# A two-stage ViT tower on one core: the second performer and the order of loading rewritten

## The chip, the cores and the metric

The program runs on one NeuronCore of a Trainium2 chip, in float32 throughout. The metric is the device time of one execution in microseconds. TensorE (PE), VectorE (DVE), ScalarE (ACT), GpSimd (POOL) and SyncE (SP, which here only issues transfers) each work through their own instruction list and meet at semaphores.

## The reference

The input is 64 images of 3 x 84 x 84. Two "performers" (linear attention with random features) follow each other, then two attention blocks on small token groups:

```python
def _performer(x, n1g, n1b, kqvw, kqvb, projw, projb, n2g, n2b, w1, b1, w2, b2, wrand):
    h = _ln(x, n1g, n1b)
    kqv = h @ kqvw + kqvb
    k, q, v = split(kqv)
    kp, qp = exp(wtx - |x|^2/2) / sqrt(m)          # of k and of q, m = 32 features
    D = einsum('btm,bm->bt', qp, sum(kp, 1))[..., None]
    kptv = einsum('btd,btm->bdm', v, kp)
    y = v + ((einsum('btm,bdm->btd', qp, kptv) / (D + 1e-8)) @ projw + projb)
    return y + gelu(_ln(y) @ w1 + b1) @ w2 + b2

t = unfold(x, 7, 4, 2);  t = performer(t, a1)      # 441 tokens of 147 numbers, out: 64 channels
t = unfold(t, 3, 2, 1);  t = performer(t, a2)      # 121 tokens of 576 numbers, out: 64 channels
t = unfold(t, 3, 2, 1) @ proj_w + proj_b           # 36 tokens of 192
h = t + attn(_ln(t));  h = h + ffn(_ln(h))         # top-k attention, then routed low-rank attention
```

`unfold` takes 3 x 3 windows with stride 2 from a padded 2D map. The second performer sees every image as a 21 x 21 map of 64 channels, cuts it into 11 x 11 windows of nine taps, and needs mean and variance over all 576 numbers of a window (the layer norm) beside the product with the 576 x 192 weights.

## The kernel before

The program has five stages one after the other: preparation of the weights, the first performer (`*_one`, 32 pairs of images), its MLP, the second performer (`*_performer`, 16 units of 4 images), its MLP (`*_mlp` both), and the attention blocks (22 groups).

**Start.** SP issues the constants `ident` and `blockmean`, then twelve loads for the first performer's weights (stage `one`, semaphore `one.w_in`), then twelve for the second's (`two`), and then image pairs from number 4 on, each once the pair four before it has landed. ACT's queue issues pairs 0 to 3 at once. A pair is three transfers (L377 to L379), 677 KB. `dve_prepare` and `pe_prepare` scale, centre and fold a weight set. Set one is prepared first, and `dve_set1` lays it out as `wa`, `wb`. Then `pe_one` runs from p = -6: `pe_streams1` (L1527) sums the squares and values of pair p+6 into 32-row groups of a PSUM bank, `pe_select1` (L1538) turns the sums of a batch of four pairs into columns, DVE makes a variance of them, POOL the power -1/2 (`pool_rstd1`, L485, 126 x 32 numbers). At p = 0 `pe_prepare(two)` and `dve_prepare(two)` stand in the lists, ahead of the first `pe_main1` (L1555 with contraction over 64 rows, L1559 over 128). `pe_one` and `act_one` begin only when set one is laid out (`w_set`).

**Second performer.** The maps lie in `y1_all` (`late`), two images to a map pair: image i in partitions 64i to 64i+63, padded to 23 x 23. A unit is two map pairs, 4 images. Per unit:

- `act_gather` and `dve_gather` (L661, L606) copy the nine taps of two images each into `xbuf`, 9 copies of 64 x 242 on either engine. Two taps are stacked in the 128 partitions, so the nine taps make five steps.
- `act_patches` squares all of `xbuf` (128 x 2420, L673), and `dve_taps` (L1144) adds the five steps up.
- `pe_main`: per image five matmuls of 121 tokens x 258 columns (L1514; column 257 is the mean) and one of a single column with the squares (L1516).
- `dve_var` and `pool_rstd`: four small DVE operations and one power on POOL, twice per unit; `dve_z` (L1134) scales the product by it and adds the bias.
- Then `act_squares`, `dve_xd`, `dve_arg`, `act_exp` make the features, `pe_kvq` (L1631, L1633), `act_kvq`, `pe_mp`, `act_mp`, `pe_y` (L1648) the attention, `dve_back` (L1174 to L1179) divides, `pool_residual` (L441) and `pool_back` (L449) add the residual.

The engines run a software pipeline of depth 3, in a loop with registers (`periods`), and all semaphores of the first performer (`k`) are moved on by SP at the change of stage. When the last unit's `y` is there, SP loads the weights of the attention blocks (12 transfers) while the second MLP runs.

## Time and profile before

| | us |
|---|---|
| median of 3 runs | 1297.43 (1296.57 to 1304.65) |
| profiled execution | 1295.99, its span 1294.1 |
| start, to about 69 | 69 |
| first performer and its join to the MLP, 69 to 383 | 314 |
| first MLP, to about 488 | 105 |
| second performer, 488 to about 731 | 243 |
| second MLP and loads, to about 783 | 52 |
| attention blocks | 511 |

The stage limits are read from the timeline. Over the span PE is busy 85% and DVE 72%, ACT 50% and POOL 35%. The profile records a float32 matmul as two instructions, so "x8" of a matmul line is four matmuls; records overlap where matmuls follow each other, so the length of a timeline row, not the mean of one record, tells what they take. Times are from the span's start.

### The profile page before, as it was taken

The numbers are of one execution on the slowest core, as the hardware profiler recorded it, in microseconds if no ns is written. First come the engines' busy times: TensorE is split into PE (matmuls) and PEld (weight loads), VectorE is DVE, ScalarE is ACT, GpSimd is POOL, SyncE is SP. The second block draws the span as 40 slices with busy tenths as digits, with TensorE's granted clock in tenths as the row PEclk, the third lists the DMA queues.
The fourth block names the chain that finished last, engine by engine and source line by source line (L and its number), as shares of the span: only waits on it lengthen the run. The fifth ranks groups of instructions, "written<-read, shape, count | busy, mean of one in ns | idle before, by whom it ended". The sixth has DMA issues, their size and how long they took to land.

```text
span 1294.1 us, 24170 instructions
## 1 busy us (share of the span) xinstructions
PE 1096.5 (85%) x7632; PEld 853.3 (66%) x7632; DVE 926.5 (72%) x4060; ACT 644.0 (50%) x1605; POOL 456.1 (35%) x411
## 2 busy tenths in 40 slices
PE   2699999999885995899999656799989898989975
PEld 1467777776663663666666335688878888888864
DVE  2266666766666975788888523779999898989972
ACT  0235444445334884565655335446655565556421
POOL 1113444324426761121122421234534444454422
PEclk9999999999886996999999686789999999999987
DMA  5322222220000000000000010000000000000000
GB/s 149 98 69 72 67 79 68 69 66 2 1 1 1 1 1 1 1 1 0 0 0 1 31 46 1 1 4 3 5 5 3 5 3 5 3 5 3 7 7 6
DMA packets 20853, 28.69 MB, mean 22 GB/s; under 512 B 3759, under 2 KB 20208, under 8 KB 20786
## 3 DMA queue, kind: packets, MB, share of 16 engines
q1 hardware_dynamic: 19114, 25.07, 6.7%
q10 hardware_dynamic: 1672, 2.77, 0.8%
q8 instruction: 37, 0.61, 0.2%
q14 instruction: 30, 0.25, 0.1%
HBM read 26.01 MB, written 1.82 MB: 22 GB/s over the span
## 4 chain that ended last, share of the span: by engine, by line
PE 30%; DVE 28%; issue 21%; POOL 8%; ACT 6%; SPq 3%; DMA 2%; ACTq 2%; POOLq 0%; DVEq 0%
DVE work L1033 6%; PE psum L1559 5%; DVE late L1383 4%; PE psum L1555 4%; PE psum L1790 3%; POOL late L563 3%; DVE work L1144 2%; DVE late L1371 2%; DVE late L1303 2%; PE psum L1678 2%; PE psum L1692 2%; DMA late<-in_x 2%; ACT late L661 2%; SPq L413 2%; PE psum L1585 2%
## 5 line engine op out<-in xcount | busy, mean ns | idle before, releaser
L1514 PE MATMUL psum<-a_wcat,work 128*121 128x258 f32 (+1 forms) x640 | 170.6, 404 | 30.4 <-DVE work L1144 30.4
L563 POOL TENSOR_TENSOR late<-late,kmask 96x648 f32<-96x648 f32 x88 | 117.3, 1344 | 156.4 <-ACT late L862 156.1
L1033 DVE SCALAR_TENSOR_TENSOR work<-psum,rstd,work 126x256 f32<-126x256 f32 x256 | 108.8, 479 | 81.1 <-PE psum L1559 81.1
L1514 PEld LDWEIGHTS psum<-a_wcat,work 128*121 128x121 f32 (+1 forms) x640 | 112.1, 189 | 70.6 <-issue 35.7
L1559 PE MATMUL psum<-work,late 128*126 128x256 f32 x512 | 130.7, 399 | 0.0
L692 ACT ACTIVATE work<-work 126x512 f32<-126x512 f32 x64 | 40.6, 634 | 156.0 <-DVE work L1033 156.0
L1559 PEld LDWEIGHTS psum<-work,late 128*126 128x126 f32 x512 | 93.4, 192 | 34.1 <-issue 22.6
L1790 PE MATMUL psum<-late 96*108 96x216 f32 x528 | 105.0, 348 | 0.0
L1790 PEld LDWEIGHTS psum<-late 96*108 96x108 f32 x528 | 90.9, 175 | 4.9
L469 POOL TENSOR_TENSOR y_mem<-work 126x512 f32<-126x512 f32 x32 | 40.6, 1270 | 149.5 <-DVE work L1066 149.5
L431 POOL TENSOR_TENSOR rstd<-var_eps,neg_half 121x2 f32<-121x2 f32 x32 | 22.6, 706 | 186.3 <-DVE var_eps L1123 186.3
L1383 DVE MATCH_REPLACE8 late<-late 108x36 f32<-108x36 f32 x528 | 87.8, 180 | 0.0
L506 POOL TENSOR_TENSOR rstd_m<-var_eps_m,neg_half 126x8 f32<-126x8 f32 (+1 forms) x40 | 74.6, 1866 | 28.4 <-DVE var_eps_m L1232 28.1
L1371 DVE MAX8 late<-late 108x8 f32<-108x36 f32 x792 | 83.3, 181 | 1.0
L1144 DVE TENSOR_REDUCE work<-work 128x484 f32<-128x2420 f32 x16 | 72.5, 4533 | 2.3 <-ACT work L673 2.3
L1555 PE MATMUL psum<-work,late 64*126 64x256 f32 x512 | 73.2, 406 | 0.5 <-DVE a_b1c L999 0.5
L661 ACT ACTIVATE late<-y_mem 64x108 f32 (+1 forms) x198 | 61.8, 312 | 17.3 <-DVE qscale L1278 14.5
L661 ACT ACTIVATE work<-late 64x242 f32 (+1 forms) x144 | 63.4, 440 | 13.2 <-PE psum L1516 10.8
L556 POOL TENSOR_TENSOR late<-late,neg_half 108x1 f32<-108x1 f32 x44 | 23.9, 543 | 128.1 <-DVE late L1295 128.0
L1758 PE MATMUL psum<-late,work 97*96 97x108 f32 x352 | 67.3, 274 | 1.3 <-ACT late L852 0.9
L1723 PE MATMUL psum<-y_mem,late 128*108 128x192 f32 (+1 forms) x220 | 49.0, 345 | 21.2 <-ACT late L661 21.2
L1759 PE MATMUL psum<-late,work 96*96 96x108 f32 x352 | 65.3, 268 | 0.0
(219 smaller groups left out, 2679.6 us busy)
## 6 DMA issues: line engine op xcount, KB each, us to landing
late<-in_x SPq DMA_DIRECT2D x28, 346.5 KB
late<-in_x SPq DMA_DIRECT2D x28, 220.5 KB
late<-in_x SPq DMA_DIRECT2D x28, 110.2 KB
out<-late SPq DMA_DIRECT2D x22, 81.0 KB
late<-in_x ACTq DMA_DIRECT2D x4, 346.5 KB
late<-in_x ACTq DMA_DIRECT2D x4, 220.5 KB
work<-in_wqkv SPq DMA_DIRECT2D x2, 436.5 KB
y_mem<-in_a_w SPq DMA_DIRECT2D x1, 480.0 KB
```

The source lines that it names most:

```text
L506: nc.gpsimd.tensor_tensor(rstd_m[par][0:st.nt, :], var_eps_m[par][0:st.nt, :], neg_half[0:st.nt, :], ALU.pow).then_inc(m["rstd"], 1)
L563: nc.gpsimd.tensor_tensor(fr.kx[:, half, :].rearrange("p (i h t) -> p i h t", i=GI, h=6), keys.broadcast_to([HALF, GI, 6, T3]), kept.broad ...
L661: return nc.scalar.activation(dst, src, ACT.Copy)
L1033: last = nc.vector.scalar_tensor_tensor(out=z1[p % 2][0:NT1, 2 * c + i, 0:NW], in0=psum[0:NT1, 2 * i + h, at:at + NW], scalar=rstd1[b % 2] ...
L1144: nc.vector.tensor_reduce(tapsum[par][:, 0:NCH * T2].rearrange("p (c t) -> p c t", c=NCH), xsqbuf.rearrange("p (c k t) -> p c t k", c=NCH, ...
L1371: last = nc.vector.max(out=top[i][:, hd, :], in_=src[:, hd, :])
L1383: last = nc.vector.match_replace(out=found_in[i + 1][:, hd, :], in_to_replace=top[i][:, hd, :], in_values=src[:, hd, :], imm_value=-HUGE)
L1514: last = nc.tensor.matmul(psum[0:st.nt, c, 0:columns], patches(st, xbuf[par], c, kk), st.wcat_all[0:rows, kk, 0:columns], start=(kk == 0), ...
L1555: nc.tensor.matmul(dst(i, c), x[rows, 2, NT1 * c:NT1 * c + NT1], wb[rows, :], start=(c % 2 == 0), stop=False, skip_group_check=True)
L1559: last = nc.tensor.matmul(dst(i, c), x[:, i, NT1 * c:NT1 * c + NT1], wa[:, :], start=False, stop=True, skip_group_check=True)
L1758: nc.tensor.matmul(dst, w_qkv[:, 0, cols], fr.hnT[:, 0, :], start=True, stop=False)
L1790: last = nc.tensor.matmul(psum[0:GT, fr.narrow, 216 * half:216 * half + 216], fr.qx[:, half, GT * i:GT * i + GT], fr.kx[:, half, 216 * i:2 ...
```

## The change

**Start.** All weights and constants are issued first: on SP twelve loads and `ident`, on ACT eleven loads and `blockmean`. Behind them SP issues pairs 1 and 3, ACT pairs 0 and 2. Both weight sets are prepared in one go ahead of everything else, and only then the streams of the first pair come on PE. `act_one` no longer waits for `w_set`.

On PE (start of the program; L1475 to L1501 are `pe_prepare`, L1527 the streams, L1555 and L1559 the first products) the kernel before has:

```order
L1527 MATMUL psum<-work 32x462 x2
L1527 MATMUL psum<-late,work 32x462 x2
L1475 MATMUL psum<-a_wcat,ones_sq 128x192 x5
L1479 MATMUL psum<-y_mem 128x192 x5
L1488 MATMUL psum<-ident,a_wcat 64x128 x10
L1488 MATMUL psum<-ident,a_bias 64x128 x2
L1496 MATMUL psum<-a_wT,y_mem 128x32 x12
L1500 MATMUL psum<-a_w1c,blockmean 128x128
L1501 MATMUL psum<-a_cols,a_w 128x1
L1555 MATMUL psum<-work,late 126x256 x4
L1559 MATMUL psum<-work,late 126x256 x4
```

and the changed one (L1464 to L1490 `pe_prepare`, L1501 the streams):

```order
L1489 MATMUL psum<-a_w1c,blockmean 128x128
L1490 MATMUL psum<-a_cols,a_w 128x1
L1464 MATMUL psum<-a_wcat,ones_sq 128x192 x5
L1468 MATMUL psum<-y_mem 128x192 x5
L1477 MATMUL psum<-ident,a_wcat 64x128 x10
L1477 MATMUL psum<-ident,a_bias 64x128 x2
L1485 MATMUL psum<-a_wT,y_mem 128x32 x12
L1489 MATMUL psum<-a_w1c,blockmean 128x128
L1490 MATMUL psum<-a_cols,a_w 128x1
L1501 MATMUL psum<-work 32x462 x2
L1501 MATMUL psum<-late,work 32x462 x2
```

The second set's preparation has moved from behind the streams of six pairs and the first selection to ahead of the first stream.

**Second performer.** POOL makes per unit six "planes" (`pool_planes`, L466 of the changed kernel): for each kernel row and column the map at stride 2, both images of a map pair at once, 128 partitions x 2 map pairs x 132 or 121 numbers. ACT and DVE copy no taps. `pe_main2` (L1629) reads the planes with a contraction of 64 rows: nine taps for each of 4 images, 36 matmuls of 257 columns per unit, alternately on the upper and the lower 64 rows and into two PSUM banks. For that SP copies the weight rows of the taps crosswise once (`swapped`). Statistics come as in the first performer: `act_square2` squares the two map pairs (128 x 1058), `pe_streams2` (L1606) sums channels five units ahead, once per 4 units `dve_window` adds up 3 x 3 windows (4 small operations), `pe_select2` (L1614) transposes, `dve_var2` and one power of 121 x 16 numbers on POOL follow. `pe_y2` (L1658) uses two 64-row halves. All loops are written out.

On POOL, from the end of the first MLP on (L539 zeroes `y2_all`, L431 is the power, L441 and L449 the residual), the kernel before has:

```order
L539 MEMSET y_mem 128x5577
L431 TENSOR_TENSOR rstd<-var_eps,neg_half 121x2 x3
L441 TENSOR_TENSOR work<-work,a_pjb 121x256
L431 TENSOR_TENSOR rstd<-var_eps,neg_half 121x2
L351 UNCONDITIONAL_BRANCH
L351 ISA
L431 TENSOR_TENSOR rstd<-var_eps,neg_half 121x2
L437 ISA
L439 REGISTER_ALU
L441 TENSOR_TENSOR work<-work,a_pjb 121x256
L430 REGISTER_ALU
L431 TENSOR_TENSOR rstd<-var_eps,neg_half 121x2
```

and the changed one (L562 zeroes `y2_all`, L466 are the planes, L438 the power, L446 the residual, L452 the sum):

```order
L559 MEMSET work 128x529
L560 MEMSET work 128x130
L466 COPY work<-late 128x2x132 x3
L466 COPY work<-late 128x2x121 x3
L562 MEMSET y_mem 128x5577
L438 TENSOR_TENSOR rstd_0<-var_eps,half 121x16
L466 COPY work<-late 128x2x132 x3
L466 COPY work<-late 128x2x121 x3
L446 TENSOR_TENSOR work<-work,a_pjb 121x256
L466 COPY work<-late 128x2x132 x3
L466 COPY work<-late 128x2x121 x3
L446 TENSOR_TENSOR work<-work,a_pjb 121x256
```

Two powers per unit have gone and six copies per unit have come, in one list with the residual; planes of unit 0 stand ahead of the long memset, those of unit u+1 ahead of the residual of unit u.

On PE, within the steady part, before (L1514 and L1516 the products, L1640 `pe_mp`, L1648 `pe_y`):

```order
L1514 MATMUL psum<-a_wcat,work 121x258 x5
L1516 MATMUL psum<-a_inv,work 121x1
L1640 MATMUL psum<-a_paug,work 128x65
L1510 REGISTER_ALU
L1514 MATMUL psum<-a_wcat,work 121x258 x5
L1516 MATMUL psum<-a_inv,work 121x1
L1648 MATMUL psum<-work 121x260
L1510 REGISTER_ALU
L1514 MATMUL psum<-a_wcat,work 121x258 x5
L1516 MATMUL psum<-a_inv,work 121x1
L1509 REGISTER_ALU
```

and after (the end of one unit's L1629, then L1640 and L1642 `pe_kvq2`, L1606 the streams, L1648 `pe_mp2`):

```order
L1629 MATMUL psum<-a_wcat,work 121x257 x2
L1629 MATMUL psum<-swapped,work 121x257
L1640 MATMUL psum<-work 65x32 x4
L1642 MATMUL psum<-ident,work 128x121
L1606 MATMUL psum<-work,hot 32x441 x2
L1606 MATMUL psum<-late,hot 32x441 x2
L1648 MATMUL psum<-a_paug,work 128x65
L1629 MATMUL psum<-a_wcat,work 121x257
L1629 MATMUL psum<-swapped,work 121x257 x2
```

The one-column matmuls have gone, the streams have come, and the attention's small matmuls stand between two halves of products, no longer between images.

The diff, cut to its core:

```diff
         @block.sync
         def _(sp):
+            load_weights(sp, ((one, "w g b inv ninv wT"), (two, "w g b ninv wT kqvb")))
+            sp.dma_start(ident[:, :], a["ident"]).then_inc(const_in, 16)
+            sp.wait_ge(zeroed, 1)
+            load_pair(sp, 1)
+            load_pair(sp, 3)
...
+            sp.wait_ge(w["mlp_set"], 2)
+            for lower, taps in ((0, NTAP - 1), (EMB, NTAP)):
+                sp.dma_start(swapped[lower:lower + EMB, 0:taps, :],
+                             two.wcat_all[EMB - lower:P - lower, 0:taps, 0:MEAN]).then_inc(x_made["swapped"], 16)
...
+        def pool_planes(pool, u):
+            if u >= 2:
+                pool.wait_ge(*k2("main", 2 * (u - 1)))
+            maps = y1_all[:, 2 * u:2 * u + 2, :].rearrange("p n (r c) -> p n r c", c=PAD1)
+            for kh, rows in ((0, S2 + 1), (1, S2)):
+                for kw in range(3):
+                    at = plane_at(kh, kw)
+                    last = nc.gpsimd.tensor_copy(
+                        planes[u % 2][:, :, at:at + rows * S2].rearrange("p n (r c) -> p n r c", c=S2),
+                        maps[:, :, kh:kh + 2 * rows - 1:2, kw:kw + 2 * S2 - 1:2])
+            last.then_inc(k["taps"], 1)
+
+        def pool_two(pool):
+            for u in range(-1, UNITS2 + 2):
+                if 0 <= u - 2:
+                    pool_back2(pool, u - 2)
+                if 0 < u + 1 < UNITS2:
+                    pool_planes(pool, u + 1)
+                if (u + 1) % 4 == 0 and u + 1 < UNITS2:
+                    pool_rstd2(pool, (u + 1) // 4)
+                if 0 <= u < UNITS2:
+                    pool_residual2(pool, u)
...
+            load_weights(act, ((one, "kqvb pjb paug w1 w2 cols"), (two, "pjb paug w1 w2 cols")))
+            act.dma_start(blockmean[:, :], a["blockmean"]).then_inc(const_in, 16)
             act.wait_ge(zeroed, 1)
-            for p in range(4):
-                load_pair(act, p)
+            load_pair(act, 0)
+            load_pair(act, 2)
...
+        def pe_main2(pe, u, h):
+            if h == 0:
+                pe.wait_ge(*k2("taps", u + 1))
+            if u:
+                pe.wait_ge(*k2("z", 2 * (u - 1) + h + 1))
+            taps = [(kk, upper, tap) for kk, pair in enumerate(TAPS) for upper, tap in enumerate(pair)]
+            for n, (kk, upper, tap) in enumerate(taps):
+                at = plane_at(*tap)
+                for i in range(2):
+                    rows = slice(EMB * i, EMB * i + EMB)
+                    weights = two.wcat_all if i == upper else swapped
+                    last = nc.tensor.matmul(psum[0:T2, 2 * h + i, 0:MEAN], planes[u % 2][rows, h, at:at + T2],
+                                            weights[rows, kk, 0:MEAN], start=(n == 0), stop=(n == len(taps) - 1),
+                                            skip_group_check=True)
...
+        def pe_two(pe):
+            pe.wait_ge(x_made["swapped"], 32)
+            for u in range(-AHEAD2, UNITS2 + 2):
+                if u == -1:
+                    pe_main2(pe, 0, 0)
+                if 0 < u < UNITS2:
+                    pe_main2(pe, u, 0)
+                if 0 <= u - 2:
+                    pe_y2(pe, u - 2)
+                if (u + 1) % 4 == 0 and 0 <= u + 1 < UNITS2:
+                    pe_select2(pe, (u + 1) // 4)
+                if 0 <= u < UNITS2:
+                    pe_main2(pe, u, 1)
+                if 0 <= u - 1 < UNITS2:
+                    pe_kvq2(pe, u - 1)
+                if u + AHEAD2 < UNITS2:
+                    pe_streams2(pe, u + AHEAD2)
+                if 0 <= u - 1 < UNITS2:
+                    pe_mp2(pe, u - 1)
```

## Rows read from the trace of the kernel before

**Rows 1.** Which stretches, busy us of each engine, from the view by windows

```profile
core 0: us, PE busy (x) PEld busy (x) DVE busy (x) ACT busy (x) POOL busy (x), PEclk, DMA share, GB/s
0.00:20.00 20.00, 2.18 (x7) 2.21 (x8) 1.71 (x9) 0.00 (x0) 4.71 (x17) 1.00 0.70 173
...
69.00:383.00 314.00, 303.58 (x2256) 222.01 (x2254) 212.04 (x498) 145.04 (x338) 114.72 (x76) 0.98 0.17 50
...
488.00:726.00 238.00, 206.10 (x972) 143.42 (x972) 188.98 (x430) 131.52 (x282) 46.07 (x64) 0.94 0.00 0
```

**Rows 2.** Timeline of the start: start us, us, engine, line, what, count, idle

```profile
16.49 0.22 DVE L971 TENSOR_REDUCE real<-ident 128x1 f32<-128x63 f32 x1 [16.49 <-DMA a_cols<-in_a_cols]
...
27.31 0.15 DVE L999 TENSOR_TENSOR a_b1c<-psum,a_cols 128x1 f32<-128x1 f32 x1
...
44.60 1.84 ACT L679 ACTIVATE work<-late 96x924 f32<-96x924 f32 x2 [8.36 <-DMA late<-in_x]
...
52.50 0.32 DVE L973 TENSOR_SCALAR a_wcat<-y_mem,a_gcol 128x192 f32<-128x192 f32 x1
...
52.76 5.55 POOL L485 TENSOR_TENSOR rstd<-var_eps,half 126x32 f32<-126x32 f32 x1 [47.51 <-DVE var_eps L1085]
...
66.90 0.15 DVE L999 TENSOR_TENSOR a_b1c<-psum,a_cols 128x1 f32<-128x1 f32 x1
...
75.59 1.13 PE L1555 MATMUL psum<-work,late 64*126 64x256 f32 x8
```

**Rows 3.** Chain that ended last, at the start: start us, us, what

```profile
52.07 3.31 PE psum L1527 x16
```

**Rows 4.** Timeline at the two edges of the second performer

```profile
487.25 4.75 POOL L539 MEMSET y_mem<- 128x5577 f32 x1 [7.08 <-ACT late L801]
...
488.35 3.78 DVE L606 COPY work<-late 64x242 f32<-64x242 f32 x1
...
721.38 0.88 DVE L1134 SCALAR_TENSOR_TENSOR work<-psum,rstd,a_bias 121x257 f32<-121x257 f32 x2 [0.18 <-POOL rstd L431]
...
729.53 0.16 DVE L1174 TENSOR_SCALAR den<-psum 121x4 f32<-121x4 f32 x1 [3.67 <-PE psum L1648]
...
730.45 0.64 POOL L449 TENSOR_TENSOR y_mem<-work 121x256 f32<-121x256 f32 x1 [3.87 <-DVE work L1179]
```

**Rows 5.** Timeline of one unit of the second performer

```profile
595.36 4.54 DVE L1144 TENSOR_REDUCE work<-work 128x484 f32<-128x2420 f32 x1
...
601.83 0.88 DVE L1134 SCALAR_TENSOR_TENSOR work<-psum,rstd,a_bias 121x257 f32<-121x257 f32 x2
...
602.74 2.67 DVE L606 COPY work<-late 64x242 f32 x9
...
602.83 0.64 PE L1631 MATMUL psum<-work 121*65 121x32 f32 x8
...
603.45 2.53 PE L1514 MATMUL psum<-a_wcat,work 128*121 128x258 f32 x10
...
608.79 4.53 DVE L1144 TENSOR_REDUCE work<-work 128x484 f32<-128x2420 f32 x1
```

**Rows 6.** Timeline of TensorE in one pair of the first performer

```profile
201.00 0.58 PE L1527 MATMUL psum<-work 96*32 96x462 f32 x2
...
202.22 0.66 PE L1585 MATMUL psum<-a_paug,work 65*128 65x65 f32 x4 [0.23 <-ACT work L712]
...
202.81 1.13 PE L1555 MATMUL psum<-work,late 64*126 64x256 f32 x8
...
203.87 1.99 PE L1559 MATMUL psum<-work,late 128*126 128x256 f32 x8
...
205.79 0.72 PE L1598 MATMUL psum<-work 64*126 64x130 f32 x8
```

**Rows 7.** Groups by form, second then first performer: busy us, mean ns, idle before

```profile
L441 POOL TENSOR_TENSOR work<-work,a_pjb 121x256 f32<-121x256 f32 x16 | 10.9, 683 | 0.4 <-DVE work L1134 0.4
...
L477 POOL TENSOR_TENSOR work<-work,a_pjb 126x512 f32<-126x512 f32 x32 | 38.0, 1187 | 65.6 <-DVE work L1033 65.6
```

More of the change, by code:

```diff
@@ L172, in build @@
         one.w0, two.w0 = 0, 1
+        one.w_loads, two.w_loads = 12, 11
         one.t0, two.t0 = 0, one.nk + 1
-        two.k0 = 1 + B
         one.m0, two.m0 = 1, 1 + one.mlp_units
@@ L523, in _ @@
                 nc.gpsimd.memset(st.bias[:, ONE:ONE + 1], 1.0)
+            nc.gpsimd.memset(hot[:, :], 0.0).then_inc(x_made["set"], 1)
+            pool.wait_ge(x_made["set"], 1)
+            for at in range(2):
+                nc.gpsimd.memset(hot[EMB * at:EMB * at + EMB, at:at + 3 * 34 + 1:34], 1.0 / F2)
             nc.gpsimd.memset(scratch[0:1, 0:1], 0.0).then_inc(const_set, 1)
@@ L830, in _ @@
             act.wait_ge(m["out"], two.m0)
[L831 removed]
+            act_two(act)
             act_mlp(act, two)
@@ L999, in dve_prepare, with dve_sum_weights1 @@
             nc.vector.tensor_tensor(st.b1c[:, :], psum[:, 1, 0:1], st.cols[:, 2:3], ALU.add).then_inc(w["mlp_set"], 1)
+        def dve_sum_weights1(dve):
+            for i in range(2):
+                nc.vector.memset(z1[i][:, :, NW:NW + 1], 1.0)
+            for i in range(BATCH):
+                last = nc.vector.tensor_copy(sum_weights[:, i, 2 * i:2 * i + 2], one.inv[:, :])
+            last.then_inc(k["w_set"], 1)
         def dve_set1(dve):
@@ L1010, in dve_set1 @@
                 last = nc.vector.tensor_copy(bias_1[:, 0, dst], one.bias[:, src])
[L1011 to L1014 removed]
             last.then_inc(k["w_set"], 1)
[L1016 removed]
+            dve.wait_ge(k["w_set"], 2)
             for i in range(2):
@@ new lines, in dve_two @@
+        def dve_two(dve):
+            for u in range(-1, UNITS2 + 2):
+                if 0 <= u - 1 < UNITS2:
+                    dve_xd2(dve, u - 1)
+                    dve_arg2(dve, u - 1)
+                if (u + 1) % 4 == 0 and u + 1 < UNITS2:
+                    dve_window(dve, (u + 1) // 4)
+                if 0 <= u < UNITS2:
+                    dve_z2(dve, u, 0)
+                if 0 <= u - 2:
+                    dve_back2(dve, u - 2)
+                if (u + 1) % 4 == 0 and u + 1 < UNITS2:
+                    dve_var2(dve, (u + 1) // 4)
+                if 0 <= u < UNITS2:
+                    dve_z2(dve, u, 1)
@@ L1264, in _ @@
             dve.wait_ge(m["out"], two.m0)
-            for x in xbuf:
-                last = nc.vector.memset(x[EMB:P, :].rearrange("p (c k t) -> p c k t", c=NCH, k=NTAP)[:, :, NTAP - 1, :], 0.0)
-            last.then_inc(x_made["zero"], 1)
-            dve_performer(dve, two)
+            dve_two(dve)
             dve.wait_ge(zeroed, 3)
@@ new lines, in pe_mp2, with pe_y2 @@
+        def pe_mp2(pe, u):
+            pe.wait_ge(*k2("kvq_copied", u + 1))
+            nc.tensor.matmul(psum[:, 4, MP2:MP2 + EMB + 1], kv.rearrange("p c m -> p (c m)"), two.paug[:, :],
+                             start=True, stop=True, skip_group_check=True).then_inc(k["mp"], 1)
+        def pe_y2(pe, u):
+            pe.wait_ge(*k2("mp_copied", u + 1))
+            if u:
+                pe.wait_ge(*k2("yn", u))
+            for h in range(2):
+                rows = slice(EMB * h, EMB * h + EMB)
+                last = nc.tensor.matmul(psum[0:T2, 5 + h, 0:2 * (EMB + 1)], qT[rows, :], mp[rows, :],
+                                        start=True, stop=True)
+            last.then_inc(k["yp"], 1)
```

483 lines of the change are left out of this document (208 added, 275 removed).

## The prediction

> **What bounds the kernel now.** I read the busy time by stage first, then the timeline inside the two stages that the change touches. Over the span PE is busiest, but what counts is each stage. In the first performer PE is busy 303.58 of 314.00 us [rows 1]: PE is the limit there, and nothing in the change shortens its pairs. In the second performer PE is busy 206.10 and DVE 188.98 of 238.00 us [rows 1], so both are near their limit. The timeline shows one unit taking 608.79 - 595.36 = 13.43 us [rows 5], and DVE fills it: the tap sum takes 4.54 us and the nine gather copies 2.67 us [rows 5]. DVE needs 188.98 / 16 = 11.8 us a unit and PE 206.10 / 16 = 12.9.
>
> The start is the third place. The first product pair that belongs to a steady rhythm (pair 1, first half) begins at 75.59 us [rows 2]. Ahead of it stand in a chain: weights at 16.49, set one prepared at 27.31, the image of pair 3 awaited until 44.60, the streams, the power on POOL from 52.76 for 5.55 us, and beside that power set two's preparation, from 52.50 to 67.05 [rows 2]. The last is what holds the first product back, since the scale factors were there at about 58.6.
>
> **The start, step by step.** Weights and constants together are 1.36 MB. At the 173 GB/s moved in the first 20 us [rows 1] that is 7.9 us; with about 2 us before the first transfer and 1 us for landing I take 11.0 for the begin of preparation, where 16.49 stood. The bounds are 9.5 and 16.49 (no gain from the new order). Set one takes 27.31 - 16.49 + 0.15 = 11.0 us, set two 66.90 + 0.15 - 52.50 = 14.55 us, both as before [rows 2]; that ends at 36.5. The images of the four first pairs (2.77 MB) are behind the weights by then: 4.13 MB at 173 GB/s are 24 us. PE then streams four pairs. Two took 3.31 us at this point [rows 3], so four take 6.6, to 43.1. From the end of pair 3's streams to the power it was 52.76 - 44.60 less half of 1.84 for the squares [rows 2] and less 1.65 for the streams [rows 3]: 5.6 us. The power is 5.55 and its small successor 0.26. So the factors are there at 54.5, four scalings take 1.7, and pair 1's first product begins at 56.2 instead of 75.59: **19.4 us gained**. Pair 0's products and the layout of set one on DVE lie beside the power.
>
> The case against this is the image loads. If pair 3 lands no earlier than 44.60, the factors come at 58.6 as before and the gain is still 75.59 - 60.3 = 15.3 us, because set two no longer stands in the way. The Trainium skill's page Trainium Kernel Development and Optimization, Key Constraints, says that queues of several engines share the same 16 DMA engines, so that a second queue saves issue time only. By that rule the new order must gain by what comes first, not by two queues, which is how the sum above counts it: bytes by the rate of the trace.
>
> **The second performer, PE's unit.** Durations are from the first performer, whose matmuls have these shapes [rows 6]:
>
> - Products: 36 matmuls of 64 rows, in 18 pairs on opposite row halves. Four such matmuls (L1555) occupy PE from 202.81 to 203.87, so a pair takes 0.53, and 18 take 9.54 us. Four matmuls of 128 rows take 205.79 - 203.87 = 1.92, 0.48 each. The bounds of a pair: 0.48 if it costs what one full matmul does, 0.565 by the row's own 1.13; 0.96 if the halves did not overlap, a rival below. I take 0.53, the row with the same contraction and all but the same columns.
> - Streams: 201.00 to 201.99 (the idle 0.23 before 202.22 taken off), 0.99 for 462 columns, so 0.94 for 441.
> - `pe_kvq2`: 603.45 - 602.83 = 0.62 [rows 5]. `pe_mp2`: half of 0.59, 0.30. `pe_y2`: two of the four in 206.44 - 205.79, taken as 0.33. Selection: one transposition per four units, 0.08. The wait for the copies ahead of `pe_mp2`: 0.25, as in the first performer [rows 6].
>
> Sum 9.54 + 0.94 + 0.62 + 0.30 + 0.33 + 0.08 + 0.25 = **12.06 us**. DVE loses 4.54 + 2.67 of its 11.8 and keeps under 5. ACT was at 131.52 / 16 = 8.2 [rows 1] and exchanges copies and a square of 2420 numbers for one of 1058. Neither can be the limit.
>
> **POOL's unit.** No row shows a copy on POOL. Below, the memset gives 4750 / 5577 = 0.85 ns a number [rows 4]: six planes (1518 numbers) cost 1.3 us. Above, the two-operand add gives (1187 - 683) / 256 = 1.97 ns a number and 0.18 us fixed [rows 7]: 4.1 us. The source is strided, the operand is one; I take 3.3, on the upper side. The loop that matters closes over POOL's order: planes of unit u+1 wait behind the sum of unit u-2, and that waits for this unit's first half. First half 4.77, scaling 0.88 [rows 5] beside `pe_y2`, division 730.45 - 729.53 = 0.92 and sum 0.64 [rows 4], planes 3.3, hand-overs 0.3: 10.8 us, under 12.06. With 4.1 it is 11.6. POOL becomes the limit where the six take more than 4.55 us, 0.76 each.
>
> Here a rule speaks against the change. The trace has the add of 256 numbers at 683 ns on POOL and nine copies of 242 in 2.67 us on DVE. The Trainium skill's page GPSIMD Engine Reference, Engine selection, says to keep elementwise work on VectorE, two-operand operations being about twice as slow on GpSimd and one-operand ones near line rate; its Performance pitfalls has about 1.9 cycles a number at 1.2 GHz while the stride is at most 8 bytes, which this one just meets. By an estimate from that page the six planes would take 2.4 us and their fixed parts, and the loop stays under PE's.
>
> The same port matters at the joint: a copy on DVE took 3.78 us instead of 0.3 beside POOL's memset of 4.75 us [rows 4]. In the changed kernel `dve_window` of the first batch will wait so behind the memset; it is counted below.
>
> **Filling and draining.** Stage begins at 487.25 [rows 4]. Two memsets of 659 numbers 0.6; four squares at 1.05 (1.84 / 2 for 924 [rows 2]) to 492.1; last streams 493.1; first half of unit 0 (its planes came at 491.2) to 497.9. The memset of 5577 ends at 496.0 and the windows after it at 497.5, so they are in time. Selection and four small operations 1.2, the power of 16 columns about half of 5.55, 2.9: 502.0. Planes of unit 1: 505.4, where PE begins unit 1. Fourteen units more: 505.4 + 14 x 12.06 = 674.2 for unit 15. Its last scaling begins 9.9 later, and from there it was 731.09 - 721.38 = 9.7 to the end [rows 4]: 693.8. Before: 731.09. **37.3 us gained.**
>
> Nothing behind moves: the loads of the attention weights begin when the stage ends, as before, and take as long.
>
> **Sum.** Against the profiled execution's 1295.99: less 19.4 and 37.3 is 1239.3. Its time lies 1.4 below the median of the runs, so 1241 is forecast.
>
> **The rivals.**
>
> 1. *POOL's planes become the limit.* At 1.0 us a copy the loop is 7.5 + 6.0 = 13.5 us, 1.45 over PE's unit, 15 times: 22 us back, **1263**. For it: small rows of 11 numbers, strided, no row of its kind. Against it: it needs 1.3 times the two-operand rate. Sign: PE idle ahead of each L1629 group, released by POOL. Chance 0.21.
> 2. *Slower: the same place with dear copies.* From 7.5 + six copies = 15.8 us the whole gain is gone, at 1.4 us a copy, 2.6 times what the two-operand rate gives for a plane. At 1.6 us the unit takes 17.1, 5.0 x 15 = 75 us more: **1316**. Chance 0.03.
> 3. *The 64-row matmuls do not overlap over nine pairs.* A pair at 0.96 makes 18 x 0.43 = 7.7 us more a unit, 123 in all: **1364**. The rows of L1555 speak against it (1.06 for four). Chance 0.02.
> 4. *The start gains less*, images or weights late: 4 us less, **1245**; with the weights no earlier than 16.49 it is 5.5 less. Chance 0.08, near the forecast.
> 5. *A lower clock after the joint.* PE stands idle there, and before the stage ran at a granted 0.94 [rows 1]. If unit 0's halves run at 1.2 instead of 2.4 GHz, each takes 9.5 instead of 4.8: up to 9 us, **1250**. Chance 0.08.
>
> The forecast itself, PE-bound near 12.06 us a unit, has 0.58.
>
> **How the numbers follow.** With a pair at 0.48 the unit is 11.2 and the stage 13 us shorter, and with 9.5 at the start 1.5 more: 1226, rounded down to 1224. Upward, rival 1 gives 1263 and with rival 4 and part of 5 1270. 1224 to 1270 leaves out rivals 2 and 3 and the worst of 1, near 0.15. 1% is about what a measurement of this kernel can tell from no change; faster than 1284 holds all but rivals 2, 3 and planes at 1.25 us or more: 0.93, within 0.03, slower 0.04.
>
> **What would show it.** Start: preparation begins near 11, set two ends near 36.5, the first half of pair 1 begins near 56. Second performer: L1629 in 4.8 us a half, the unit 12.1 us, POOL's copies 0.5 to 0.6 us, PE idle only ahead of L1648. First product of unit 1 about 18 us after the first MLP ends, stage end 37 us earlier relative to its begin. The forecast is wrong where copies take over 0.76 us, or 18 pairs take much over 9.5 us.

## The result, and the profile after

| | before | after |
|---|---|---|
| median | 1297.0 (1296.5 to 1304.7) | 1218.6 (1214.8 to 1221.7) |
| profiled span | 1294.1 | 1219.9 |
| start, first performer, first MLP | 487.3 | 477.9 |
| second performer, to its last sum | 243.8 | 181.3 |
| second MLP and loads | 52.3 | 52.8 |
| attention blocks | 510.7 | 507.9 |

The ratio is 0.938 (0.934 to 0.943): 6% faster, where 1241 us was forecast in a range of 1224 to 1270. In the profiled spans 74.2 us are gone: 62.5 in the second performer (37.3 forecast), 9.4 ahead of it (19.4 forecast), and 2.3 behind it, where nothing was to move. (That stretch takes 560.5 to 563.4 us in the kernels below whose later stages are the same, so its 2.3 us lie within what differs from one execution to the next.)

The view by windows, to be read against [rows 1]:

```profile
core 0: us, PE busy (x) PEld busy (x) DVE busy (x) ACT busy (x) POOL busy (x), PEclk, DMA share, GB/s
0.00:20.00 20.00, 5.90 (x25) 5.00 (x25) 3.10 (x11) 0.00 (x0) 5.11 (x20) 1.00 0.71 170
60.00:374.00 314.00, 302.28 (x2236) 220.84 (x2234) 210.33 (x495) 144.51 (x338) 114.85 (x76) 0.97 0.18 55
478.00:660.00 182.00, 168.97 (x1524) 128.90 (x1524) 67.52 (x178) 59.09 (x151) 74.59 (x138) 0.97 0.00 1
```

In the second performer DVE fell from 189 to 68 us and PE from 206 to 169. PE is the limit now, and spends 13 us of the 182 idle. The timeline of PE in one unit, against [rows 5]:

```profile
531.11 0.39 PE L1658 MATMUL psum<-work 64*121 64x130 f32 x4
531.34 0.38 PE L1629 MATMUL psum<-a_wcat,work 64*121 64x257 f32 x1
...
534.81 0.38 PE L1629 MATMUL psum<-swapped,work 64*121 64x257 f32 x1
...
535.33 0.66 PE L1640 MATMUL psum<-work 121*65 121x32 f32 x8
535.83 0.30 PE L1642 MATMUL psum<-ident,work 121*128 121x121 f32 x1
536.06 0.56 PE L1606 MATMUL psum<-work,hot 128*32 128x441 f32 x2
...
536.93 0.44 PE L1648 MATMUL psum<-a_paug,work 65*128 65x65 f32 x2
...
541.30 0.39 PE L1658 MATMUL psum<-work 64*121 64x130 f32 x4
```

The unit is 541.30 - 531.11 = 10.19 us; 12.06 was forecast. Every fourth unit, with the selection, takes 11.1, and the last ones, without streams, 9.9: 10.32 on average from unit 2 to unit 15. The second half's first pair starts at 531.34 and its ninth at 534.81: 3.47 / 8 = 0.433 us a pair. POOL in the same unit:

```profile
528.01 0.68 POOL L446 TENSOR_TENSOR work<-work,a_pjb 121x256 f32<-121x256 f32 x1
533.13 0.64 POOL L452 TENSOR_TENSOR y_mem<-work 121x256 f32<-121x256 f32 x1 [4.44 <-DVE work L1185]
533.71 2.29 POOL L466 COPY work<-late 128x264 f32<-128x264 f32 x6
```

Six planes take 2.29 us (3.3 forecast) and are done at 536.0, 1.3 us before PE wants them.

The start, where [rows 2] stood before; ScalarE first, whose L705 squares an image when it has landed:

```profile
24.18 1.28 ACT L705 ACT_TABLE_LOAD   x1 [24.18 <-DMA late<-in_x]
...
44.78 0.56 ACT L712 ACTIVATE work<-psum 128x462 f32<-128x462 f32 x1
50.13 0.97 ACT L705 ACTIVATE work<-late 96x924 f32<-96x924 f32 x1 [4.80 <-DMA late<-in_x]
56.65 0.97 ACT L705 ACTIVATE work<-late 96x924 f32<-96x924 f32 x1 [5.54 <-DMA late<-in_x]
...
68.88 0.97 ACT L705 ACTIVATE work<-late 96x924 f32<-96x924 f32 x1 [0.93 <-DMA late<-in_x]
```

These are the images of pairs 5, 6 and 8: they come 6.2 us apart. PE:

```profile
47.73 0.99 PE L1501 MATMUL psum<-work 96*32 96x462 f32 x2 [0.41 <-DVE stat L1081]
...
51.16 0.99 PE L1501 MATMUL psum<-work 96*32 96x462 f32 x2 [1.67 <-ACT work L705]
...
52.86 2.07 PE L1529 MATMUL psum<-work,late 64*126 64x256 f32 x8
54.86 3.40 PE L1533 MATMUL psum<-work,late 128*126 128x256 f32 x8
58.19 1.13 PE L1529 MATMUL psum<-work,late 64*126 64x256 f32 x8
...
62.08 1.13 PE L1529 MATMUL psum<-work,late 64*126 64x256 f32 x8
...
71.50 1.11 PE L1559 MATMUL psum<-a_paug,work 65*128 65x65 f32 x4 [1.30 <-ACT work L738]
72.54 2.08 PE L1529 MATMUL psum<-work,late 64*126 64x256 f32 x8
74.55 3.78 PE L1533 MATMUL psum<-work,late 128*126 128x256 f32 x8
```

Pair 0's products begin at 52.86, behind the streams of pair 5, which waited for its image; pair 1's begin at 62.08 (75.59 before, 56.2 forecast). The same matmuls take 1.13 or 2.07 us: the granted clock was 0.50 (1.2 GHz) from about 38 to 44, 48 to 57 and 72 to 78 us. In the kernel before, the record shows 1.00 up to 66 us. For the beginning of a run this record must be read beside the length of the matmuls. First the kernel before, then the changed one, then e11 below, which keeps PE occupied from the start:

```profile
53.58 1.01 PE L1527 MATMUL psum<-work 96*32 96x462 f32 x2
25.25 3.57 PE L1464 MATMUL psum<-a_wcat,ones_sq 128*128 128x192 f32 x10 [2.88 <-DVE y_mem L979]
24.33 1.89 PE L1470 MATMUL psum<-a_wcat,ones_sq 128*128 128x192 f32 x10
```

All three show a granted 1.00, and the first two have the lengths that go with 0.50 (streams of 1.01 us where 0.58 is the fast one; ten records in 3.57 us where e11 needs 1.89). By these lengths the kernel before ran slowly from its first matmul at 17.8 us up to 56.5, and the changed one from 13.1 to 30.2.

### The profile page after: what moved, and what is told of

It reads as the page before. It is cut to its first block, busy times and chain, and to the rows that moved or that the text cites. A ratio compares the mean times of both kernels' runs of the same rounds, so it can differ in the third digit from the quotient of the medians.

```text
span 1219.9 us, 24361 instructions
## 1 busy us (share of the span) xinstructions
PE 1059.3 (87%) x8180; PEld 839.5 (69%) x8180; DVE 801.5 (66%) x3795; ACT 568.4 (47%) x1465; POOL 481.3 (39%) x483
## 3 DMA queue, kind: packets, MB, share of 16 engines
q10 hardware_dynamic: 2432, 1.92, 0.6%
## 4 chain that ended last, share of the span: by engine, by line
PE 40%; DVE 27%; issue 11%; POOL 7%; ACT 6%; SPq 4%; DMA 4%; ACTq 1%; DVEq 0%; POOLq 0%
PE psum L1629 9%; DVE work L1040 7%; PE psum L1533 5%; DVE late L1372 4%; PE psum L1529 3%; DMA late<-in_x 3%; PE psum L1807 3%; POOL late L586 3%; DVE late L1360 2%; DVE late L1292 2%; PE psum L1694 2%; PE psum L1708 2%; ACT late L642 2%; SPq L420 2%; PE psum L1559 2%
## 5 line engine op out<-in xcount | busy, mean ns | idle before, releaser
L1533 PE MATMUL psum<-work,late 128*126 128x256 f32 x512 | 133.8, 406 | 0.0
L1629 PE MATMUL psum<-a_wcat,work 64*121 64x257 f32 x576 | 131.8, 380 | 0.2 <-POOL work L466 0.2
L1629 PE MATMUL psum<-swapped,work 64*121 64x257 f32 x576 | 131.8, 380 | 0.0
L1629 PEld LDWEIGHTS psum<-a_wcat,work 64*121 64x121 f32 x576 | 101.4, 180 | 11.8 <-issue 1.8
L1629 PEld LDWEIGHTS psum<-swapped,work 64*121 64x121 f32 x576 | 101.4, 180 | 7.7
L1529 PE MATMUL psum<-work,late 64*126 64x256 f32 x512 | 73.7, 408 | 0.0
L1153 DVE SCALAR_TENSOR_TENSOR work<-psum,rstd,a_bias 121x257 f32<-121x257 f32 x64 | 28.1, 480 | 56.5 <-PE psum L1629 53.2
## 6 DMA issues: line engine op xcount, KB each, us to landing
late<-in_x SPq DMA_DIRECT2D x30, 220.5 KB
```

Of the source, the lines that this page charges most:

```text
L1529: nc.tensor.matmul(dst(i, c), x[rows, 2, NT1 * c:NT1 * c + NT1], wb[rows, :], start=(c % 2 == 0), stop=False, skip_group_check=True)
L1533: last = nc.tensor.matmul(dst(i, c), x[:, i, NT1 * c:NT1 * c + NT1], wa[:, :], start=False, stop=True, skip_group_check=True)
L1629: last = nc.tensor.matmul(psum[0:T2, 2 * h + i, 0:MEAN], planes[u % 2][rows, h, at:at + T2], weights[rows, kk, 0:MEAN], start=(n == 0), st ...
```

## Experiments on the second performer

e1 to e5 were measured once each. The changed kernel's own times spread over 7 us; e2 to e5 differ from it by 12 us and more, e1 by 2, which is no difference.

Theory A: a pair of 64-row matmuls is cheap since two weight loads hide behind it. Theory B: every long run has this step. e1 replaces each nine pairs by nine 128-row matmuls, with products that are not the reference's.

```
-  for i in range(2):
-      matmul(psum[.., 2*h+i, ..], planes[u%2][rows, h, ..], weights[rows, kk, ..])
+  matmul(psum[.., 2*h+n%2, ..], planes[u%2][:, h, ..], two.wcat_all[:, kk, ..])
```

> The changed kernel, with nine matmuls over all 128 rows per half of a unit in the place of nine pairs over 64 rows (two images' maps are contracted together, so the products are not the reference's; everything else is as in the changed kernel). Theory A, that a pair of 64-row matmuls costs less than one 128-row matmul because the weight loads of one half run beside the matmul of the other: a step goes from 0.43 us to the 0.48 us that L1559 shows in the first performer, a half from 3.9-4.1 to 4.3-4.4 us, the unit from 10.2 to about 11.0, the whole about 13 us slower although it has half the matmuls. Theory B, that any run of nine steps costs 0.43 each and that short runs of four are what made 0.48 and 0.53: a half stays at 3.9 us and the time at about 1219 us.

1220.9 us; a half is one row of the timeline:

```profile
530.07 4.16 PE L1626 MATMUL psum<-a_wcat,work 128*121 128x257 f32 x18
```

Its unit is 10.28 us (10.19 in the changed kernel): nine full matmuls take what nine pairs take. A falls, B holds. e2 does image 0's nine taps, then image 1's:

> The changed kernel with the nine taps of image 0 first and then the nine of image 1, so that neighbouring matmuls use the same 64 rows. Overlap by alternation (both theories of the pair's cost): 18 single steps of 0.43 to 0.48 us, a half of 7.8 to 8.6 us, the unit near 18.5 us, the whole 120 to 140 us slower. If the order of issue did not matter, no change.

1369.2 us, the unit 15.9. Around the change from image 0 to image 1:

```profile
566.01 0.59 PE L1629 MATMUL psum<-a_wcat,work 64*121 64x257 f32 x2
566.45 0.70 PE L1629 MATMUL psum<-swapped,work 64*121 64x257 f32 x4
566.88 0.70 PE L1629 MATMUL psum<-a_wcat,work 64*121 64x257 f32 x4
567.42 0.59 PE L1629 MATMUL psum<-swapped,work 64*121 64x257 f32 x2
567.85 0.59 PE L1629 MATMUL psum<-a_wcat,work 64*121 64x257 f32 x2
```

Within one image ("x2", one matmul) the step is 0.43 us for a single matmul, what a pair costs in turns. Only where the image changes do two matmuls run side by side ("x4"), about 0.7 us saved each of the three times a unit; that is why the unit is 15.9 and not the 18.5 expected. The turns are worth 15.91 - 10.19 = 5.7 us a unit. The whole lost 151 us and not 120 to 140, because the granted clock fell to 0.50 at 676 us and stayed there to the end of the stage, where a unit took 29.8. PE had waited 0.52 us just before and had been busy nearly all of the 170 us ahead of that; why the clock fell and stayed low isn't known.

Then why did four 128-row matmuls cost 0.48 each in [rows 6]? Theory C: a change between 64-row and 128-row matmuls costs about 0.2 us, and short runs bear it; theory D: it does not. e5 is e1 with two of the nine taps as 64-row pairs:

```
+  if n in (2, 6):   # a pair on opposite row halves, as in the changed kernel
+      ...
+      continue
```

> As e1 (128-row matmuls, a step 0.437 us), but two of the nine steps of each half are pairs over 64 rows (the products are again not the reference's). Theory C: each change between the 64-row and the 128-row division of the array costs about 0.2 us, which is what made L1555's four 0.53 a pair and L1559's four 0.48 each. Four changes a half, 0.8 us: a half of 4.7-4.8 instead of 3.95-4.1 us, the unit 11.9, the whole about 25 us over e1's 1220.9. Theory D: the 0.2 us belongs to the begin of a run behind a wait or a change of PSUM bank: a half stays at 4.0 us and the whole at 1221.

1241.6 us, 21 more than e1. Its timeline, one half:

```profile
527.90 1.08 PE L1633 MATMUL psum<-a_wcat,work 128*121 128x257 f32 x4
528.91 0.70 PE L1629 MATMUL psum<-a_wcat,work 64*121 64x257 f32 x4
529.54 1.56 PE L1633 MATMUL psum<-a_wcat,work 128*121 128x257 f32 x6
531.03 0.70 PE L1629 MATMUL psum<-a_wcat,work 64*121 64x257 f32 x4
531.66 1.13 PE L1633 MATMUL psum<-a_wcat,work 128*121 128x257 f32 x4
532.72 0.49 PE L1662 MATMUL psum<-work 64*121 64x130 f32 x4
```

The unit is 11.83 us (527.90 to its successor at 539.73) against e1's 10.28, and holds eight more changes: 1.55 / 8 = 0.19 us each. C holds. D's other forms fall too: no row above has a wait, and e1 already changes its PSUM bank with every matmul. C explains both rows the forecast used: 2 x 0.433 + 0.19 = 1.06 for two pairs, 4 x 0.433 + 0.19 = 1.92 for four full matmuls. e8 takes two such changes out of each unit of the first performer, by making one half's 128-row matmuls first:

> The changed kernel with the first half of each pair of the first performer turned round: the four 128-row matmuls (L1533) first, then the four over 64 rows, which then stand next to the 64-row matmuls of the attention and of the second half. By theory C two changes of division a pair go, 0.4 us x 32 = 12 us: 1206. By theory D nothing goes: 1218.

1229.8 us, slower. PE's part did shrink by 0.35 us a unit, but the unit grew from 9.39 to 9.94: the 64-row matmuls now end the sums of both images, so DVE starts 3.1 us behind the first matmul instead of 2.3, and PE waits at the end of the loop:

```profile
213.15 0.66 PE L1572 MATMUL psum<-a_paug,work 65*128 65x65 f32 x4 [1.13 <-ACT work L738]
```

In the changed kernel that wait is 0.23. Both theories had left this out.

Rival 1 said that POOL's planes could be the limit. e3 adds nine copies of a plane a unit ahead of the six, behind the sum; e4 does the same with the planes and copies ahead of that sum in POOL's list.

```
-  if 0 <= u - 2: pool_back2(pool, u - 2)
   if 0 < u + 1 < UNITS2: pool_planes(pool, u + 1)      # e3, e4: nine copies more inside
+  if 0 <= u - 2: pool_back2(pool, u - 2)               # e4 only
```

> The changed kernel with nine more copies of 264 numbers per unit on GpSimd (into unused memory, ahead of the six planes). The loop over GpSimd's order, as in the prediction: first half 4.0, scaling, division, sum, hand-overs 2.5, planes 2.3, together 8.9, and 9 x 0.435 = 3.9 more is 12.8 us a unit against PE's 10.2: 2.6 us x 14 = about 36 us slower, and PE idle ahead of L1629 by GpSimd's copy. If GpSimd only had to be less busy than PE, its 2.3 + 3.9 + 1.3 + 0.7 = 8.2 us a unit would fit into 10.2 and nothing would change.

> As e3, and in GpSimd's list the copies stand ahead of the sum of unit u-2 (L452), so that they no longer wait for this unit's first half. By the loop theory the unit comes back to 10.2 to 10.6 us and the whole to within 8 us of the changed kernel. If it is GpSimd's busy time or the shared port that costs, it stays as slow as e3.

e3 1274.4, e4 1230.9. With the same copies the ordinary unit is 14.1 us in e3 and 10.19 in e4, as in the changed kernel, so the loop over POOL's list counts, as forecast, and not its busy time. e3 lost more than expected, 56 us instead of 36. Its PE groups show both reasons:

```profile
L1636 PE MATMUL psum<-a_wcat,work 64*121 64x257 f32 x576 | 158.3, 435 | 31.2 <-POOL work L473 31.2
```

31.2 us of waiting for the planes, and matmuls of 435 ns instead of 380, since the granted clock fell to 0.88 (500 to 640 us; 1.00 in the changed kernel). e4 is 12 us slower than the changed kernel, and 8 at most were expected. Its ordinary units are right, but in some places an operation of DVE stands still while POOL copies:

```profile
492.62 8.68 DVE L1176 SCALAR_TENSOR_TENSOR work<-xd,work 121x256 f32<-121x256 f32 x1
```

The same operation takes 0.43 us in the changed kernel (L1169 there). Here it ends with POOL's run of 21 copies and an add, at 501 us. That makes the filling 6 us longer, and one later unit, where it takes 2.91 us and PE then waits for DVE and runs at 1.2 GHz for some 5 us, is 16.4 us instead of 10.8. So the rival that e4 was to test, the port that DVE and POOL share, costs nothing in an ordinary unit but isn't free.

## Experiments on the start

e6 puts the old start back (weights on one queue, four image pairs on ScalarE's, set two prepared beside the first power), with the new second performer:

> The changed kernel's second performer with the start of the kernel before (loads in the old order, pairs 0 to 3 on ACT's queue, set two prepared ahead of the first product). Steady lines of the first performer (the selection of batch 1) stand at 88.1 us before and 79.0 us after, so the start is worth 9.1 us: 1227 to 1229 us. If the prediction's 19 us had been gained and lost again elsewhere by the new second performer, the time would be near 1238.

1232.3 (1229.9 to 1234.3): the start is worth 13.7 us against the changed kernel's 1218.6. By the profiles of the kernel before and the changed one it was 9.1 at the power of batch 1 (86.58 for 95.69). e6's profile has that power at 99.3, 3.6 us later than the kernel before with the same start: set two was prepared 2.1 us later (69.2 for 67.1), and the slow stretch behind it lasted to 75 us instead of 70. What brought that about, no run shows; one profile of each is too little. e9 is the changed kernel again, beside e10 to e12:

> The changed kernel itself, as the reference for the three kernels beside it: 1218 us within 4.

1217.8 (1216.7 to 1219.6). Its profiled span is 5.0 us shorter than that shown above, and 4.7 of them are there by the power of batch 1, which stands at 81.85. The third slow stretch is missing, which makes about 3 of them; the rest had been gained by 70 us (L1559 at 69.96 for 71.50).

```profile
70.55 1.13 PE L1529 MATMUL psum<-work,late 64*126 64x256 f32 x8
71.61 1.99 PE L1533 MATMUL psum<-work,late 128*126 128x256 f32 x8
```

So the start gained 9 to 14 us, by the execution (95.69 less 86.58, or less 81.85). What kept the rest of 19.4? e7 gives every slot its own semaphore and loads pairs 4, 6 and 8 from ScalarE's queue:

```
-  eng.wait_ge(slot_in[p % 4], 48 * (p // 4))
+  # ten semaphores; act: load_pair for 4, 6, 8 ahead of its first square
```

> The changed kernel with one landing semaphore per slot, so that no transfer of the first ten pairs waits for another's landing, and pairs 4, 6, 8 on ACT's queue, 5, 7, 9 on SP's. If one queue's rate is the limit of the start (pairs 5 to 8 land 6.1 us apart, 111 GB/s, while 173 GB/s moved with two queues), pair 5 lands by about 44, the first product starts near 49 instead of 52.9, and the whole gains 4 to 8 us: 1211 to 1215. If the sixteen engines behind both queues are the limit, the time stays at 1217 to 1219.

1225.9 (1224.2 to 1227.9), slower, and outside both expectations. ScalarE itself stood in the issue of the transfers (9 to 12 us for each first part of pairs 4, 6 and 8, with no semaphore to wait for) and did its first square at 51 us:

```profile
37.84 9.53 ACTq L388 DMA_DIRECT2D late<-in_x  x1
...
49.94 1.28 ACT L704 ACT_TABLE_LOAD   x1 [49.94 <-issue]
```

e10 has the ten semaphores alone, e11 has 66 extra matmuls in PE's idle stretches (30 ahead of the weights, the others ahead of its waits), e12 both:

```
+  def fill(n):   # the result is not read
+      for _ in range(n): matmul(psum[:, 7, 0:P], ones_sq, ones_sq)
```

> Each of the ten image slots has its own semaphore, so SP no longer waits for pair 0 to land (24.1 us in the changed kernel) before it issues pair 4; all other loads stay on their queues, and ScalarE issues nothing new. Theory I (late images hold pair 0's first product): pair 5's square begins before 48 us instead of 50.13, the first product before 50.5 instead of 52.86, and the kernel gains 2 to 3 us, 1215 to 1217. Rival (the low clock and the power on GpSimd set the start anyway): within 1 us of the changed kernel beside it.

> TensorE gets 66 extra matmuls of 128 columns, whose result nobody reads, in its idle stretches of the first 75 us: 30 ahead of the first weights, the rest ahead of its waits for VectorE and ScalarE during the preparation, the selection and the first pairs. Theory W (TensorE fell to 1.2 GHz in 38 to 44, 48 to 57 and 72 to 78 us because it had stood idle ahead): the granted clock stays at 1.0 up to 80 us, the four streams take 3.4 us instead of 5.9, the first product 1.1 instead of 2.1, and the kernel takes about 1213 us, since 2.5 us of streams, 2.3 of the first product and 2.7 of the third stretch come back less what the late images keep. Rival (idle time is not what brings it down, or the extra matmuls hold up more than they give): same clock pattern, 1218 to 1223 us.

> Both edits together: own semaphores for the slots, and the extra matmuls. If both theories hold, pair 1's first product comes near 56 us, the time that the prediction gave, instead of 62.08, and the kernel takes 1208 to 1211 us. If only the clock matters, it is within 1 us of the kernel with the extra matmuls alone; if neither does, 1218 or more.

1218.8, 1216.7 and 1218.1: all three within 1.2 us of e9. e10's images came no earlier (pair 5 at 49.57), so the wait on a semaphore held nothing. In e11 the matmuls ran fast from the first to 42 us, set two took 13.3 us instead of 16.3, and the four pairs were streamed by 38.9 us instead of 44.7. It gained 1 us at most:

```profile
44.16 3.59 PE L1520 MATMUL psum<-ident,work 128*126 128x16 f32 x16 [4.38 <-ACT work L712]
```

PE idled 4.38 us, as L712 stands in ScalarE's list behind the square of pair 4, which waited for its image until 42.56, and the clock fell again. e13 loads pair 4 from ScalarE's queue, e14 moves L712 ahead of that square and pair 0's products right behind the selection, e15 does both, e16 both and extra matmuls.

> Own semaphores for the slots and the image of pair 4 on ScalarE's queue, where its issue ends before ScalarE's first square; pairs 5 and up follow on SP, so every later pair should land about 6 us sooner. Theory I (images hold pair 0's products): pair 5's square starts before 45 us instead of 49 to 50, the first product near 49.5 instead of 52, pair 1's first near 59; 1214 to 1216 us. Rival (order and clock alone): 1217 to 1219.

> Only the lists change: ScalarE copies the sums of the first four pairs ahead of the square of pair 4, and TensorE makes both halves of pair 0's products right behind the selection, ahead of the streams of pairs 4 and 5. Theory O (order): the first product begins near 47 us, beside the power, and pair 1's first near 57.5, held by the image of pair 6 (55 us); 3 to 4 us faster than the changed kernel, 1214 us. Rival (images, or the 1.2 GHz that TensorE has there): pair 1's first product stays near 61 us, and the time at 1217 to 1219.

> Both: the order of the lists and pair 4's image on ScalarE's queue. If both hold, pair 1's first product comes at 56 to 57 us and the kernel takes 1212 us. If the low clock alone is to blame, pair 1's first product stays behind 60 and the time over 1216.

> As the kernel with both, and TensorE gets 54 extra matmuls of 128 columns ahead of the weights and in its waits during the preparation. If the clock stays at 2.4 GHz through the streams, the selection comes at 39.5 us, the power ends at 48.5, and pair 1's first product begins near 52: 1208 us. If it falls in spite of it, as after 42 us in the kernel with the extra matmuls alone, 1212 us as without them.

1220.0, 1219.4, 1219.6, 1216.9 (each 3 to 6 us from lowest to highest): nothing gained that stands clear of that. In e14 the order did what was meant, with pair 0's products at 45.25 and pair 1's at 57.88, and PE lost all of it again:

```profile
68.39 0.97 ACT L705 ACTIVATE work<-late 96x924 f32<-96x924 f32 x1 [0.84 <-DMA late<-in_x]
...
71.09 1.12 PE L1561 MATMUL psum<-a_paug,work 65*128 65x65 f32 x4 [2.30 <-ACT work L738]
72.14 2.08 PE L1531 MATMUL psum<-work,late 64*126 64x256 f32 x8
```

The image of pair 8 lands at 68.4, its square stands ahead of pair 0's copies (L738) on ScalarE, and PE waits for those at 71. In the starts with the new weights' order that matmul comes at 69.9 to 71.5, with two exceptions: e7 with 81.0, and e13 with 74.2, where pair 4 itself, on ScalarE's queue, landed at 49 and the selection waited for it. So once the order is mended (e14), the image loads end the start. The transfers of the changed kernel from 24 to 66 us, in 40 slices:

```profile
DMA  1971111111583121692111393111394113842111
GB/s 51 263 200 47 47 50 47 50 47 50 126 282 105 47 70 49 149 279 76 49 49 49 98 334 73 49 49 49 116 276 117 47 50 79 306 120 68 66 47 50
```

Most of the time the share is one tenth at 48 GB/s, what two busy engines of 16 (0.125) would give, and then it is high at 250. At 48 GB/s the 220.5 KB of a pair's third load are 4.6 us. Its source has the two images as outer dimension, where the first load has 96 rows. By the Trainium skill, page DMA: Bandwidth & Descriptors, section Why a DMA increments its semaphore by 16 and not by 1, a transfer is shared among the largest number of engines up to 16 that divides the slowest dimension of both its sides, so this one would go to two. By that rule two loads of 64 rows each would run on 16. e17 does that, e18 with e14's order:

```
-  eng.dma_start(slot[:, 2, 0:T1], a["x"][2*p:2*p+2, 0:EMB, S1:XCOLS])
+  for i in range(2):
+      eng.dma_start(slot[EMB*i:EMB*i+EMB, 2, 0:T1], a["x"][2*p+i, 0:EMB, S1:XCOLS])
```

> The third load of each pair (220.5 KB, a source whose outer dimension is 2) is issued as two loads of 64 rows, one for each image; same bytes, same queue. Theory N (that load runs on few of the 16 engines, at 48 GB/s for 4.6 us of the 6.2): the stretches of 48 GB/s go, a pair takes about 2.8 us (677 KB at 245 GB/s), ScalarE never waits for an image after its first square, pair 0's copies stop waiting for pair 8, and the selection of batch 1 comes near 72 us instead of 74 to 79: 1211 to 1213 us. Rival (the queue's rate comes from its issue or from the memory, not from that load's form): images still land 6 us apart, 1217 to 1219.

> The same with the sums of the first four pairs copied ahead of the square of pair 4 and pair 0's products right behind the selection. With the images out of the way the order should now show: pair 1's first product near 55 us, 1208 to 1210 us. If the order gains nothing here either, within 1 us of the kernel with the two loads alone.

e17 takes 1214.0 us (1213.7 to 1214.5), ratio 0.934 (0.931 to 0.937), e18 1216.2 (1215.6 to 1217.2). The stretches of 48 GB/s are gone; e17 from 17 to 30 us:

```profile
DMA  9999999999999999999999999999999999999999
GB/s 294 241 251 245 250 256 268 268 277 295 247 243 246 213 257 261 260 232 311 223 220 219 218 236 251 299 255 282 244 230 235 268 238 276 266 300 234 258 218 235
```

The case's runs agree with the rule. SP's queue alone, from 24 us on, moves 250 GB/s, more than two queues did before (173, at a share of 0.70 [rows 1]). All ten pairs have landed by 37 us, where pair 8 came at 68. The theory of the load's form holds, and its expected gain nearly: 1214.0 for 1211 to 1213, with batch 1's selection at 73.7. Only 4 us are gained: pair 1's first product still comes at 61.26, as the weights are prepared by 40.7 us and PE works at 1.2 GHz from 39 to 46 and from 50 to 56.

How the 4 us come about is shown only in part. All four times of e17 lie below all eight of the changed kernel, and the same edit made on e14's list (e18) gives 3.2 us as well. Against the profile shown above, the wait at 71 and the slow stretch behind it are gone (batch 1's power at 81.36 for 86.58). But e9, the same kernel as that one, has it at 81.85 without the edit. Of the 3.2 us between e9's and e17's profiled spans, 0.5 are there by then, and 2.6 come between the last pairs of the first performer and the second, where the granted clock was 0.93 in e9 and 1.00 in e17 (310 to 340 us). The same holds for e18, for which 1208 to 1210 was expected and whose order gains nothing more: pair 1's first product is at 57.61; L1562, which reads pair 0's copies, is 2.1 us earlier than in e17 (67.34 for 69.47), a slow stretch at 69 to 72 us eats that up (batch 1's power at 80.88), and its clock was 0.92 from 310 to 340. Whether these differences of the clock are chance or belong to the kernels stays open.

## Why the prediction was wrong

The direction was right and so was what limits the second performer, PE and not POOL; the time was 22 us too high and outside the range. Against the profiled execution the miss is 17.6 us (1239.3 for 1221.7), and it hides errors against each other: the stage gained 25.2 us more than forecast, the start 10.0 less, and the stretch behind the stage gained 2.3. Had the start gained what was forecast, the miss would have been about 28. Step by step:

- **A pair of 64-row matmuls, 0.53 us**, is the step that failed. It costs 0.433, 18 x 0.097 = 1.7 us a unit less, 28 us in all for 16 units, more than the whole miss of 22. Its lower bound, 0.48, came from a run of four full matmuls [rows 6] that carries the same 0.19 of a change in row division (e1, e5), so it bounded nothing. That a pair costs what one full matmul does was named and set aside.
- **Streams, `pe_kvq2`, `pe_mp2`, `pe_y2`, wait**: the rest of the unit was 2.52 us forecast. 10.19 - 18 x 0.433 = 2.4. The selection was put at 0.08 a unit and costs 0.93 in every fourth, 0.23 a unit.
- **POOL's planes, 3.3 us**: 2.3 for six, 0.38 each, between the bounds of 1.3 and 4.1 and nearer the lower. The estimate by the Trainium skill's page GPSIMD Engine Reference, Performance pitfalls, was 2.4 and fixed parts; the trace, with 2.29, is just under it and far from my 3.3. Rival 1 did not come: PE waited 0.2 us for planes. With 1.3 us of slack, e3 shows what it costs when that is gone. The prices beside rivals 1 and 2 were misread: by the two-operand rate a plane is 4.1 / 6 = 0.68 us, so 1.0 us is 1.5 times and 1.4 us 2.1 times that rate, not 1.3 and 2.6.
- **Filling, unit 1 at +18.2 us**: it began 495.83 - 477.90 = 17.9 after the stage. Right, with luck: the power ended 15.6 us in and not 14.8, and the planes behind it took 2.3 and not 3.3.
- **Stage, 37.3 us**: 62.5. The units are 10.32 on average, 1.74 less than 12.06; fourteen of them are 24.4 of the 25.2 us missing.
- **Start, 19.4 us**: 9.1 in the profile, about 13.7 by e6's medians. Preparation began at 11.9 (11.0 forecast), set two ended at 39.3 (36.5), since its 16.3 us ran at 1.2 GHz up to 30.2 us and again from 37. The factors were there at 54.1 (54.5), but by errors that cancelled: the streams ended at 44.7 instead of 43.1, and from there to the power it was 3.7 us instead of 5.6. The step of the start that failed is "pair 0's products lie beside the power": they stood behind the streams of pair 5, and ran at 1.2 GHz, so pair 1's came at 62.08 and not 56.2. With the order mended it still came at 57.88, and then the image of pair 8 held the loop to 71 us (e14). I had counted four pairs of images by the mean rate of 173 GB/s; the others came at 677 KB / 6.2 us = 109, for the form of one load.
- **Rival 5, a lower clock after the joint**: 0.91 from 480 to 500 us, then 1.00; under 2 us. The clock cost more in the start, where I had not looked for it.

## What to carry to other kernels

Price a matmul by a row from a run as long as the new one, and take the change of row division out as a term of its own; a "lower bound" from short runs isn't one. For an earlier start, write down for each of the first units which entry of which engine's list waits for which transfer; in e14 moving work ahead gave nothing, as a later image then ended last. Look at the DMA share as well as GB/s: here the long stretches at a tenth were one load on few engines, and its form mended them (e17). Before a few microseconds are put down to an edit, look at the same kernel's other executions: the changed kernel's two profiles are 5 us apart. And compare the length of a known matmul, not only the granted clock, where a run begins.

## What the runs showed of the hardware

- Two 64-row matmuls on opposite halves in turn: 0.433 us for 257 columns, as one of 128 rows (e1) and as a single one of 64 rows whose neighbours use the same half (e2). A change between 64 and 128 rows: 0.19 us (e5).
- POOL copies 264 strided numbers of 128 partitions in 0.38 us in a run, and raises 16 columns to a power in 2.90, 32 in 5.45.
- A DVE operation (121 x 256) took 8.68 us instead of 0.43 beside 21 copies and an add of POOL in a row (e4).
- The granted clock of the same program differs between executions: from 72 to 78 us 0.50 in one and 1.00 in another, 4.7 us apart by then. Extra matmuls in idle stretches kept it at 1.00 up to 42 us (e11) in one kernel, and in e16 it fell at 34 in spite of them. Ahead of the first fall the record shows 1.00 although the matmuls can have the lengths of 0.50 (0.53 us and 0.33 us for the same record of 192 columns, before and after 30.2 us).
- An engine that issues transfers can stand still in the issue: 9 to 12 us on ScalarE, with several pairs ahead in the queue (e7). That a full queue is the reason was not tested.
